# One-hots of the token lists moved from GpSimd to VectorE, in the third step of every pair

### Which function is being tuned?

```python
x = x + _L0_xattn_ref(_layernorm(x, axis=-1), ctx_1024, ctx_1024, mask_BxSxS2_ik1, WQ_w, WQ_b, WK_w, WK_b, WV_w, WV_b, WO_w, WO_b)
x = x + _L0_ffn_ref(_layernorm(x, axis=-1), router_w, up_w, down_w)
...
router_logits = jnp.einsum('bsd,de->bse', x, router_w)
routing_weights = jax.nn.softmax(router_logits, axis=-1)
topk_weights, topk_indices = jax.lax.top_k(routing_weights, K)      # 8 experts, K = 4
topk_weights = topk_weights / jnp.sum(topk_weights, axis=-1, keepdims=True)
h = jax.nn.gelu(jnp.einsum('bsd,edh->bseh', x, up_w))
expert_outputs = jnp.einsum('bseh,ehd->bsed', h, down_w)
gathered = jnp.take_along_axis(expert_outputs, topk_indices[:, :, :, None], axis=2)
output = jnp.sum(topk_weights[:, :, :, None] * gathered, axis=2)
```

### What was edited?

`find_rows` is cut in two. `find_rows` keeps the copy of the slots to float32 and the sixteen one-hots; in trips 2 to 7 VectorE runs it in step 2, between the low halves of the transposed probabilities and `normalise` of `x2n`. The block comparison and the spread go into `find_blocks`, which GpSimd runs in step 2 (before: step 1), once VectorE's copy has set `row_ready`. For the last two pairs VectorE runs both, one after the other.

```diff
-        def find_rows(engine, pair):
-            engine.wait_ge(routing, ROUTE_STEPS * pair + ROUTE_SLOTS)
-            apart(engine)
-            engine.tensor_copy(slot_float[:, :, :], slot_parts[:, :, :, :].rearrange("p k b e -> p k (b e)")).then_inc(row_ready, 1)
-            engine.wait_ge(row_ready, pair + 1)
-            apart(engine)
-            blocks = [P, 2 * EXPERTS, BLOCKS]
+        def find_rows(engine, pair, first=0, count=2 * EXPERTS):
+            if first == 0:
+                engine.wait_ge(routing, ROUTE_STEPS * pair + ROUTE_SLOTS)
+                apart(engine)
+                engine.tensor_copy(slot_float[:, :, :], slot_parts[:, :, :, :].rearrange("p k b e -> p k (b e)")).then_inc(row_ready, 1)
+                engine.wait_ge(row_ready, pair + 1)
+                apart(engine)
+            for n in range(first, first + count):
+                found = engine.tensor_scalar(in_row[:, n, :], row_number[:, :], slot_row[:, n:n + 1], None, ALU.is_equal)
+            if first + count == 2 * EXPERTS:
+                found.then_inc(in_row_ready, 1)
+
+        def find_blocks(engine, pair):
+            blocks, full = [P, 2 * EXPERTS, BLOCKS], [P, 2 * EXPERTS, 3, BLOCKS]
             engine.tensor_tensor(block_gap[:, :, :], bcast(slot_start[:, :].unsqueeze(2), blocks),
                                  bcast(block_start[:, :].unsqueeze(1), blocks), ALU.subtract).then_inc(gap_ready, 1)
-            for n in range(2 * EXPERTS):
-                found = engine.tensor_scalar(in_row[:, n, :], row_number[:, :], slot_row[:, n:n + 1], None, ALU.is_equal)
-            found.then_inc(in_row_ready, 1)
             engine.wait_ge(gap_ready, pair + 1)
             apart(engine)
             engine.tensor_scalar(in_block[:, :, :], block_gap[:, :, :], 0.0, None, ALU.is_equal).then_inc(block_found, 1)
             engine.wait_ge(block_found, pair + 1)
             apart(engine)
-            full = [P, 2 * EXPERTS, 3, BLOCKS]
             engine.tensor_tensor(spread[:, :, :, :], ...
...
 (VectorE, slot(i, g))
                 if next_x:
                     normalise(xn, x_in, mv1, rs1, rs1_done, xn_done, i + 1)
+                if g == 2 and real_pair(i, -2) and real_pair(i, 0):
+                    if not isinstance(i, int) or i >= 3:
+                        dve.wait_ge(t_full, t_use(i - 1, 3, "list1") + 1)
+                    find_rows(dve, i - 2)
                 if places:
                     route(i, g, 10)
                 if "x2" in bank_uses(i, g):
...
             find_rows(dve, PAIRS - 2)
+            find_blocks(dve, PAIRS - 2)
...
             find_rows(dve, PAIRS - 1)
+            find_blocks(dve, PAIRS - 1)
...
 (GpSimd, slot(i, g))
-                if g == 1 and real_pair(i, -2) and real_pair(i, 0):
+                if g == 2 and real_pair(i, -2) and real_pair(i, 0):
                     if not isinstance(i, int) or i >= 3:
                         pool.wait_ge(t_full, t_use(i - 1, 3, "list1") + 1)
-                    find_rows(pool, i - 2)
+                    pool.wait_ge(row_ready, i - 1)
+                    apart(pool)
+                    find_blocks(pool, i - 2)
```

### What does the profiler show before the change?

How to read it: one execution, slowest core, us unless ns; L and a number is a source line. 1 busy time by engine, 2 the same in 40 slices (tenths; PEclk the granted TensorE clock), 3 DMA queues, 4 the chain that set the end, 5 groups by cost and what they waited for, 6 DMA issues and landing times.

```text
span 830.5 us, 22708 instructions
## 1 busy us (share of the span) xinstructions
PE 723.5 (87%) x7281; PEld 623.8 (75%) x7282; DVE 478.2 (58%) x1434; ACT 462.0 (56%) x1184; POOL 337.1 (41%) x361
## 2 busy tenths in 40 slices
PE   5889989897979897742599999999999999999986
PEld 4678878786868786531488888888888888888774
DVE  4757888878787888866244444444533334333332
ACT  4567778686867676711265655556544444444432
POOL 3103127273736362710335444454444455443432
PEclk9899999999999999955699999999999999999999
DMA  8302121212121110102134433443223333222321
GB/s 298 115 2 71 53 84 39 82 38 83 38 82 38 57 38 1 39 1 76 39 90 101 91 93 95 101 89 52 43 44 51 51 51 44 41 48 33 52 34 20
DMA packets 31657, 51.82 MB, mean 62 GB/s; under 512 B 4128, under 2 KB 26400, under 8 KB 29440
## 3 DMA queue, kind: packets, MB, share of 16 engines
q0 software_dynamic: 13632, 18.62, 13.5%
q1 hardware_dynamic: 16976, 25.32, 9.1%
q10 hardware_dynamic: 1008, 7.34, 2.7%
HBM read 37.77 MB, written 13.50 MB: 62 GB/s over the span
## 4 chain that ended last, share of the span: by engine, by line
PE 66%; DVE 18%; issue 8%; ACT 5%; DMA 1%; DVEq 1%; SPq 0%; POOL 0%; POOLq 0%; ACTq 0%
PE bank L485 20%; PE bank L486 19%; PE bank L487 18%; PE bank L531 3%; PE bank L525 2%; DVE rows L1075 2%; PE bank L501 2%; DVE probs L1042 2%; DVE pt L1025 2%; PE bank L517 1%; DVE bn L1063 1%; ACT pt L844 1%; DVE zt_lo L1025 1%; DVE lead L1118 1%; DVE v_lo L1052 1%
## 5 line engine op out<-in xcount | busy, mean ns | idle before, releaser
L1408 DVE TENSOR_TENSOR pt<-probs 128x512 f16<-128x512 f32 (+1 forms) x156 | 100.6, 645 | 247.7 <-ACT probs L977 247.7
L1603 POOL DMA_INDIRECT out<-y_rows,place_id x71 | 115.6, 1628 | 207.4 <-DVE y_rows L1427 183.4
L976 ACT ACTIVATE probs<-bank 128x512 f16<-128x512 f32 (+1 forms) x156 | 87.3, 560 | 189.2 <-PE bank L487 189.2
L485 PE MATMUL bank<-v_hi,e_w 128*128 128x256 f16 (+1 forms) x624 | 163.6, 266 | 10.7 <-issue 5.8
L487 PE MATMUL bank<-v_hi,e_w 128*128 128x256 f16 (+1 forms) x624 | 163.6, 265 | 0.0
L486 PE MATMUL bank<-v_lo,e_w 128*128 128x256 f16 (+1 forms) x624 | 163.1, 265 | 0.0
L485 PE MATMUL bank<-e_w,probs 128*128 x568 | 155.3, 273 | 4.3 <-DVE y_rows L1427 3.8
L486 PE MATMUL bank<-e_w,probs 128*128 x568 | 155.3, 273 | 0.0
L487 PE MATMUL bank<-e_w,pt 128*128 x568 | 154.8, 273 | 0.0
L835 ACT ACTIVATE probs<-probs,low 128x128 f32<-128x128 f32 x256 | 99.6, 394 | 7.4 <-DVE low L1042 7.2
L1592 POOL DMA_INDIRECT rows<-normed,place_id x71 | 72.8, 1026 | 53.6 <-issue 44.8
(11 more groups left out here) (213 smaller groups left out, 1732.7 us busy)
## 6 DMA issues: line engine op xcount, KB each, us to landing
stage<-in_expert_w SPq DMA_DIRECT2D x9, 1024.0 KB, 4.8
stage<-in_expert_w ACTq DMA_DIRECT2D x7, 1024.0 KB, 5.0
e_w<-in_attn_w SPq DMA_DIRECT2D x3, 768.0 KB, 8.3
x_in<-in_x SPq DMA_DIRECT2D x8, 256.0 KB, 4.5
ctxt<-in_ctx_t SPq DMA_DIRECT2D x8, 256.0 KB, 2.6
x_res<-in_x SPq DMA_DIRECT2D x8, 256.0 KB, 2.9
out<-x SPq DMA_DIRECT2D x8, 256.0 KB, 2.2
normed<-rows SPq DMA_DIRECT2D x8, 256.0 KB, 2.2
```

The lines of the kernel that those rows point to most:

```text
L485: pe.matmul(dst, left_hi, right_hi, start=first, stop=False, skip_group_check=check)
L976: act.activation(act_hi[:, q, :, 0:width], flat, ACT.Gelu_apprx_tanh, scale=1.0 / W_SCALE).then_inc(gelu_hi_done, 1)
L1408: dve.tensor_tensor(act_lo[:, q, :, 0:width], act_f[:, q % 2, :, 0:width], act_hi[:, q, :, 0:width], ALU.subtract).then_inc(act_ready, 1)
L1603: pool.indirect_dma_start(out=out_flat, out_offset=bass.IndirectOffsetOnAxis(ap=place_id[:, places(t) + sub:places(t) + sub + 1], axis=0), ...
```

### How long did it take before?

| | us |
|---|---|
| time, median of 3 runs (lowest to highest) | 830.98 (830.32 to 832.74) |
| time of the profiled execution | 832.22 |
| its span in the profile | 830.5 |
| busy: TensorE, VectorE, ScalarE, GpSimd | 723.5, 478.2, 462.0, 337.1 |
| VectorE busy in 225 to 270 us of the span (45 us) | 37.70 |
| TensorE busy in the same stretch, at a granted clock of 1.00 | 39.77 |
| GpSimd busy in the same stretch | 24.00 |

### What did the forecast say?

No engine was taken as full: a chain of hand-overs (ScalarE, VectorE's `normalise` of `x2n`, TensorE) sets the 42 us trip. 3.0 + 1.2 - 0.5 = 3.7 us, six trips 22 us: 853 us, 843 to 861 us in 8 cases of 10.

### What happened to the run time?

Run time went up by 4.2%.

The changed kernel takes 866.12 us (864.38 to 868.13) beside 830.74 us for the kernel before: slower by a ratio of 1.0422, 95% interval 1.039 to 1.0454, which is 35 us. 853 us was forecast.

The account below looks back on a forecast made before the run.

Parts of the forecast that it names:

- That the work lands on the path, and that GpSimd's relief is worth little: Step 2: sixteen one-hots leave GpSimd, off the chain, for VectorE right before `normalise` of `x2n`; GpSimd's earliness counts 0.5 us.
- 3.0 us a trip for the one-hots and their copy: VectorE ahead of `normalise`: one-hots 2.69 us, copy 0.17 us, with the hand-over between them 3.0 us on the chain.
- 1.2 us a trip for the collision with GpSimd: VectorE seems to stand still beside GpSimd's spread of 1.55 us; 1.2 us added, less than the whole spread.
- 0.5 us a trip back from `lead`: Early GpSimd frees up to 1.5 us on VectorE; low half of V also needs ScalarE, so 0.5 us counted.
- The sum, "3.0 + 1.2 - 0.5 = 3.7 us a trip": One-hots with copy, plus collision, less the `lead` gain, in trips 2 to 7: 22 us, giving 853 us.
- it says 860 us: Forecast time with the whole spread and the block subtraction in VectorE's way; without the collision 846 us.
- The strongest way to the other side: Later VectorE and TensorE idle absorbs 3 us, `lead` gives up to 1.5 us: near 824 us; chance faster 0.04, within 0.3% 0.03.

### Why was the prediction wrong?

The main cause of the 35 us: in each of six trips VectorE, whose program order paces this stage, spends 4.86 us on the one-hots ahead of the normalising of `x2n`, and TensorE stands idle for it (4.97 us in the first five, 3.48 us in the last). 2.9 us of this are work; 2.0 us VectorE stands still beside two operations of GpSimd. On top, TensorE's clock is at its lower level when it resumes, which costs about 1.6 us a trip. With the spread held back so that it runs beside no one-hot the kernel took 851.6 us, with the wait filled by spare matmuls 857.9 us, with both 842.6 us, against 866.1 us for the change as it is and about 832 us before.

**That the work lands on the path, and that GpSimd's relief is worth little: right.** TensorE's wait for `x2n` rose from 0.19 to 4.97 us, and GpSimd's 56 us less of busy time are worth 0.5 us a trip, most of it in `lead`, VectorE's comparison of the logits in the next step.

**3.0 us a trip for the one-hots and their copy: right.** With nothing beside them they took 2.88 us from copy to `normalise`.

**1.2 us a trip for the collision with GpSimd: too small.** It was 2.0 us: 4.66 us for sixteen one-hots in place of 2.69 us. The prediction charged less than GpSimd's spread alone and nothing for its block subtraction. The trace before gave no reason for this discount: there `lead` lasted as long as GpSimd's weight subtraction beside it (they end at 273.08 and 272.93 us). VectorE was at work on the one-hots during all of the block subtraction (0.62 us) and of the spread (1.58 us), and lost 0.5 us to the first and 1.5 us to the second. The Trainium skill, "SBUF — State Buffer", section "Who interferes with whom", says that GpSimd and VectorE share one pair of ports as an exclusive lock, and that a `tensor_scalar` of VectorE can enter a mode that needs it. The trace agrees for GpSimd's operations with two inputs; beside its one-input block comparison (0.94 us) the one-hots went on at 0.15 us each. In which mode the one-hots ran no run shows.

**0.5 us a trip back from `lead`: right.** `lead` fell from 1.86 to 0.28 us, since GpSimd's weight subtraction no longer ran beside it, but the next operation then waited 1.05 us for ScalarE and began only 0.46 us sooner. 0.09 us more came from `normalise`, which no longer ran beside GpSimd's one-hots.

**The sum, "3.0 + 1.2 - 0.5 = 3.7 us a trip": a term was missing.** It took the time behind the wait to stay as it was, and put a fall of TensorE's clock at nothing. In the changed kernel the granted clock was 0.50 behind the idle stretch, and the transposes and the projection took 3.33 us instead of 1.89 us: 1.44 us (1.3 to 1.7 us in the first five of the six trips), and 0.2 us more from a second fall in the same trip. Filling the wait with spare matmuls took this away and left `normalise` as late as it was: the clock stayed at 1.00 behind it, the time fell by 8.2 us. Even with the collision at its full 2.2 us the prediction's sum gives 4.7 us a trip and 859 us (it says 860 us), 7 us less than was measured. The Trainium skill, "TensorE: Matmul & The Clock Gate", section "Why this matters for your kernels", warns that idle gaps between bursts of matmuls drop TensorE's throughput; the trace agrees, with 0.50 granted behind the wait of 4.97 us and 1.00 where it was filled down to 1.04 us.

2.9 + 2.0 + 1.6 - 0.5 = 6.0 us a trip, the 48.0 us instead of 42.0 us that the trips take; six of them give 36 us, where 35 us was measured (the trips near the ends of the stage differ a little). Of the 13 us by which the forecast missed, about 5 us are the collision (six times 0.8 us) and about 8 to 10 us the clock, less the small remainders.

**The strongest way to the other side, that idle moments later in the trip take up the 3 us: it did not come.** With the one-hots behind the low half of `x2n`, in front of a wait of VectorE, the kernel still took 861.7 us; 1.3 us of 4.86 us were taken up, and TensorE waited 3.59 us a step later. The picture of one critical operation, `x2n`, was too narrow: the scores and the low half of z, which stand behind it in VectorE's order, are on the path as well. There too, holding GpSimd's block work back until the one-hots were made was worth 20 us (841.7 us). The prediction's own figure for this way, near 824 us, is also off: six times 1.5 us less than 831 us is 822 us.

### What carries over to other kernels?

When work moves to an engine whose order paces the stage, add three things: its own time (here 2.9 us), the whole of the other engine's tensor-tensor operations that now run beside it (2.2 us, of which 2.0 us were lost), and what the longer wait does to TensorE's clock, here a third as much as the wait's growth (1.6 and 4.8 us). Idle time in the receiving engine's totals (VectorE was 58% busy before the change) says little; look at what it does behind the place of insertion. If two engines must split a piece of work, let the second begin when the first has finished its part, if the result is not needed before: one wait more on GpSimd gave back 14 to 20 us here.

### What did the hardware show that was not expected?

- A wait of 4.97 us cost TensorE 1.44 us more, since it resumed at the 1.2 GHz level. Waits of 3.00 us were followed by the low clock in three of five trips; with 1.03 us left unfilled it stayed at 1.00. Behind waits of 1.8 us the clock fell in some trips of one kernel and not in others, the kernel before among them, so that trips of equal work differ.
- What a fall of the clock costs depends on where it comes: in the kernel before, a trip with a fall behind the `xn` transposes took 42.1 us and one without 41.9 us, though the scores came 0.9 to 1.2 us later behind these transposes. Behind the `x2n` transposes a fall cost 1.5 us of the trip.
- Whether VectorE stood still went with the kind of GpSimd's operation. Beside sixteen one-input operations of GpSimd the two `normalise` operations took 0.81 us together, against 0.73 us with GpSimd idle. Beside one two-input operation of GpSimd the same pair for `xn` took 1.83 us (timelines of VectorE and GpSimd before the change):

```profile
281.55 1.83 DVE L1075 TENSOR_SCALAR rows<-x_in,mv,rs 128x256 f32<-128x256 f32 x2
...
280.78 2.13 POOL L1504 TENSOR_TENSOR e_w<-stage,e_w  x1
```
